# The additive mask of the last attention phase enters the scores by two matmuls of 64 rows each, in place of two of 128 rows

**Profile.** One profiled execution on the slowest core, in us unless ns is written; L12 is line 12 of the kernel. 1 busy time (PEld: TensorE's weight loads), 2 busy tenths in 40 slices (PEclk: granted clock), 3 DMA queues, 4 the chain that ended last, 5 costly groups with the idle time before them and its releaser, 6 DMA issues. The chain is left out here.

```text
span 1975.2 us, 52932 instructions
## 1 busy us (share of the span) xinstructions
PE 1752.9 (89%) x13247; PEld 1494.5 (76%) x13248; DVE 1389.3 (70%) x4484; ACT 1320.4 (67%) x3660; POOL 854.7 (43%) x2194
## 2 busy tenths in 40 slices
PE   5777679999997999979999999699999994788887
PEld 3444468888886999967888888588888883677776
DVE  5777658878876888866887887588888885233332
ACT  4444368888884777757888887588888883333343
POOL 1222044554541222224555453467877776133232
PEclk9999779999998999988999999899999997899999
DMA  8980000000000000000000000001111110111110
GB/s 233 391 345 0 1 14 12 12 13 12 12 11 2 0 0 0 0 1 1 0 0 0 0 0 1 21 24 28 34 32 31 32 33 31 30 35 33 33 33 21
DMA packets 76443, 74.60 MB, mean 38 GB/s; under 512 B 33077, under 2 KB 61896, under 8 KB 76368
## 3 DMA queue, kind: packets, MB, share of 16 engines
q1 hardware_dynamic: 71760, 64.85, 10.2%
q0 software_dynamic: 4320, 8.53, 1.2%
q10 hardware_dynamic: 288, 0.34, 0.1%
HBM read 30.02 MB, written 44.12 MB: 38 GB/s over the span
## 5 line engine op out<-in xcount | busy, mean ns | idle before, releaser
L1039 PE MATMUL xa_ps_o<-xa_vb,xa_pt 128*128 128x96 f32 x2048 | 246.6, 274 | 0.0
L1039 PEld LDWEIGHTS xa_ps_o<-xa_vb,xa_pt 128*128 128x128 f32 x2048 | 239.4, 192 | 0.1
L884 ACT ACTIVATE xa_pt<-xa_ps_pt 128x512 f32<-128x512 f32 x256 | 139.1, 595 | 96.5 <-PE xa_ps_pt L958 96.5
L1206 PE MATMUL ffn_ps_h<-ffn_xdt,w1t 128*128 128x128 f32 x1536 | 184.4, 276 | 0.4 <-ACT ffn_xdt L1172 0.4
L1287 DVE TENSOR_TENSOR exp_hg<-exp_silu,exp_ps_u 128x256 f32<-128x256 f32 x142 | 59.8, 421 | 174.0 <-ACT exp_silu L1272 174.0
L696 DVE TENSOR_REDUCE xa_mx<-xa_ps_s 128x8 f32<-128x512 f32 x256 | 164.9, 686 | 22.5 <-PE xa_ps_s L974 19.0
L1206 PEld LDWEIGHTS ffn_ps_h<-ffn_xdt,w1t 128*128 128x128 f32 x1536 | 178.9, 194 | 0.7 <-ACT ffn_xdt L1172 0.7
L848 POOL TENSOR_TENSOR xa_km<-xa_kt,const_sb 128x256 f32<-128x256 f32 x256 | 152.6, 617 | 36.5 <-ACT xa_kt L897 28.7
L702 DVE TENSOR_TENSOR xa_pr<-xa_ps_s,xa_mx 128x512 f32<-128x512 f32 x256 | 163.6, 680 | 0.2
L974 PE MATMUL xa_ps_s<-xa_km,xa_qm 64*128 64x256 f32 x1024 | 149.0, 410 | 4.0 <-POOL xa_km L848 4.0
L878 ACT ACTIVATE xa_pr<-xa_pr 128x512 f32<-128x512 f32 x256 | 147.2, 622 | 3.7 <-DVE xa_pr L702 0.8
(11 more groups left out here) (273 smaller groups left out, 4708.4 us busy)
## 6 DMA issues: line engine op xcount, KB each, us to landing
x_sorted<-no_row SPq DMA_DIRECT2D x1, 34320.0 KB, 91.2
xa_cn<-in_ctx_dram SPq DMA_DIRECT2D x128, 64.0 KB, 1.8
exp_xg<-x_sorted SPq DMA_DIRECT2D x71, 66.0 KB, 1.8
w1e<-in_L_ffn_w_dram SPq DMA_DIRECT2D x1, 4096.0 KB, 14.4
xa_mi<-in_mask_BxSxS_ik_dram SPq DMA_DIRECT2D x128, 32.0 KB, 2.2
out_dram<-exp_y,exp_token POOLq DMA_INDIRECT x71, 2.3
x_sorted<-x_sb,place POOLq DMA_INDIRECT x64, 2.4
x_sb<-in_x_dram SPq DMA_DIRECT2D x1, 512.0 KB, 5.2
```

Source lines behind the costliest of these rows:

```text
L884: nc.scalar.activation(pt[:, 512 * hf:512 * hf + 512], ps_pt[hf][:, :], ACT.Copy).then_inc(s["pt_sb"], 1)
L1039: last = nc.tensor.matmul(ps_o[:, 2 * VW * g:2 * VW * g + av_w], pt[:, P * g:P * g + P], vb[(r + 1) % RING][:, 2 * VW * g:2 * VW * g + av_ ...
L1206: last = nc.tensor.matmul(ps_h[c][:, 0:P], k.w1t[:, j, c, :], xdt[:, :, j:j + S], start=j == 0, stop=j == 2)
```

**Timings so far.**

| | us |
|---|---|
| median of 3 runs | 1973.05 (1969.74 to 1973.36) |
| profiled execution, its own time | 1976.97 |
| span of its instructions | 1975.2 |
| fifth phase in it | about 1242 to 1640 |
| of that, the loop at an even pace | 1270 to 1638 |

**Task.**

```python
q = jnp.einsum('bsd,hdk->bhsk', query, Wq) / scale
k = jnp.einsum('bsd,hdk->bhsk', key, Wk) / scale
v = jnp.einsum('bsd,hdk->bhsk', value, Wv)
scores = jnp.einsum('bhsk,bhtk->bhst', q, k)
scores = jnp.where(mask[:, None, :, :] == 0, jnp.float32(-1000000000.0), scores)
attn = jax.nn.softmax(scores, axis=-1)
out = jnp.einsum('bhst,bhtk->bhsk', attn, v)
...
x = x + _L1_xattn_ref(_layernorm(x), ctx_1024, ctx_1024, mask_BxSxS2_ik1, ...)
```

**Change tried.** A new bf16 tile `twice`, 128 rows by 128 columns, is filled once at the start of the phase by two copies on VectorE: rows 0 to 63 hold two 64 x 64 identities side by side, and so do rows 64 to 127. The mask matmul of bank 0 takes rows 0 to 63 of `twice` as stationary and rows 0 to 63 of mb as moving operand, that of bank 1 rows 64 to 127 of both. Each still writes 128 x 512 values; since the two halves of mb are equal, the result is the same. The waits, the DMAs, the write of mb and the scores' own matmuls stay as they are.

```diff
@@ softmax_attention, tiles @@
         if masked:
             mi = sb("mi", [P, 2, S], I32)
             mb = sb("mb", [P, 2, S], BF16)
+            twice = sb("twice", [P, 2, S], BF16)
@@ VectorE, ahead of the loop @@
                 last.then_inc(s["consts"], 1)
+                if masked:
+                    for h2 in range(2):
+                        rows = slice(S * h2, S * h2 + S)
+                        nc.vector.tensor_copy(twice[rows, :, :], k.const[rows, C_ID + S * h2:C_ID + S * h2 + S].unsqueeze(1)
+                                              .broadcast_to([S, 2, S]))
@@ TensorE, scores of t+3 @@
                             for hf in range(2):
-                                nc.tensor.matmul(ps_s[:, hf, :].rearrange("p (g c) -> p g c", g=4), k.identb[:, :],
-                                                 mb[:, :, :].rearrange("p b c -> p (b c)").unsqueeze(1).broadcast_to([P, 4, P]),
+                                rows = slice(HALF * hf, HALF * hf + HALF)
+                                nc.tensor.matmul(ps_s[:, hf, :].rearrange("p (g c) -> p g c", g=4),
+                                                 twice[rows, :, :].rearrange("p h c -> p (h c)"),
+                                                 mb[rows, :, :].rearrange("p b c -> p (b c)").unsqueeze(1).broadcast_to([S, 4, P]),
                                                  start=True, stop=False)
```

**Outcome.** Change in run time: -0.5%.

The changed kernel takes 1963.03 us (median of 6 runs, 1962.09 to 1964.59), the kernel before 1973.20 on the same chip (6 runs, 1969.74 to 1976.20): 0.995, with a 95% interval of 0.9938 to 0.9962, or 7.5 to 12.2 us less. The profiled executions are further apart, 1976.97 and 1962.37 of own time.

The account below looks back on a forecast made before the run. TensorE bounds early turns; late, time passes from engine to engine. 3.5 + 3.5 + 1.3 + 1.4 + 1.5 - 0.35 = 10.9, rounded to 10.5, from 1973.05 gives 1962.5 us; own range 1958.5 to 1966, chance 0.52.

Parts of the forecast that it names:

- The block: TensorE's stretch in each turn from product L1039 through the mask to the scores' transposes: 3.06 us against 3.35, 0.29 less.
- the pair in turns: Rival, chance 0.15: the two mask matmuls run one after the other, a block saves 0.07, kernel 1970.8 us.
- the emptied array: Rival, chance 0.05: each change between row halves empties the array, block 3.56 us, 0.21 more, kernel 1981.
- the dearer pair of 0.28: Estimate from a skill page's 3.07x for four row tiles: mask pair 0.28 in place of 0.22, kernel near 1965.
- the reading by which no turn would get shorter: Skill page: emptying PSUM may be the bound; for all turns that leaves only the casts' 0.35, kernel 1973.4.
- Early turns: Twelve tiles, 1270 to 1340: TensorE alone sets the pace, each gives 0.29, turns of 5.54 us, 3.5 in all.
- Late turns: 32 tiles from 1394.68 to 1593.38: time passes between engines, three blocks of 0.29 in eight turns count, 3.5 us.
- Between and end: Nine tiles from 1340 to 1394.68 give half, 1.3 us; the last eight, from 1593.38, give 1.4.
- The first three turns: Start of the fifth phase: one chain, the block counts in full, about 0.6 in two at half clock: 1.5 us.
- The casts: Two casts added ahead of the loop, which all engines wait for: 0.35 us longer on the path.
- every turn gives its block: Rival, chance 0.10: no engine is full, so 61 turns give 0.29 each, 18.8 us in all, kernel 1954.
- the slower write: Rival, chance 0.14: earlier TensorE moves more mask writes into km, some 25 late turns lose 0.23 each, kernel 1968.

**Why the prediction was right, and where it was off.**

**The block** was put at 3.06 and is 3.05, each part within 0.02: entry 1.86 (1.88), pair 0.23 (0.22), scores 0.96 (0.96). Of the ends for the pair, the lower held: the second copy cost 0.21, and half of the edit alone gave 0.09. With that the rivals of the pair in turns and of the emptied array fall, and so do the dearer pair of 0.28 and the reading by which no turn would get shorter.

**Early turns** were to be 5.54. They alternate between 5.69 and 5.53, 5.61 in the mean, and twelve of them give 2.64 us, not 3.5. What the step left out is the next chain. Its room was read from VectorE's 0.60 us of wait for TensorE's product. But the chain passes through that very product, so this wait is part of it and no room. The room stood at its other end, in the early turn of before that the prediction read:

```profile
1303.18 1.19 POOL L848 TENSOR_TENSOR xa_km<-xa_kt,const_sb 128x256 f32<-128x256 f32 x2
```

km ends at 1304.37, 0.10 before the mask at 1304.47; where TensorE waits for it, 0.055 lie between. So the chain, which takes two turns, had only 0.05 us of room. VectorE and GpSimd of after, in the tile ahead of the mask at 1298.15:

```profile
1292.57 0.26 DVE L716 RECIPROCAL xa_ri<-xa_ps_o 128x16 f32<-128x16 f32 x1 [0.45 <-PE xa_ps_o L1047]
...
1294.02 0.18 DVE L380 BATCH_NORM_AGGREGATE xa_ln_mv<-xa_ln_st 128x2 f32<-128x6 f32 x1
...
1294.28 0.19 POOL L387 TENSOR_TENSOR xa_ln_ve<-xa_ln_mv,xa_ln_eps 128x1 f32<-128x1 f32 x1 [1.44 <-DVE xa_ln_mv L380]
...
1296.91 1.19 POOL L854 TENSOR_TENSOR xa_km<-xa_kt,const_sb 128x256 f32<-128x256 f32 x2
```

The product's end releases L716, L380 closes the layer norm's sums, GpSimd runs on to km, which ends at 1298.10, and the mask's matmul follows at 1298.15. Every second turn TensorE waits some 0.16 us for it. The kernel without mask matmuls shows the same chain, with a wait of 0.20 at 1297.60; the pair written twice, at 5.74, is above it.

**Late turns** were to give three blocks of 0.29 in eight, 0.87 us a cycle and 3.5 in all. They gave 1.38 and 5.32. The step that failed is the size of a block on this path, more than the count. The prediction's own path from 1463.58 can be laid beside the same one of after, which starts at 1453.42. The rows stand in the earlier trace rows, but for that of L1039, from the timeline of before:

```profile
1467.65 1.92 PE L1039 MATMUL xa_ps_o<-xa_vb,xa_pt 128*128 128x96 f32 x16
```

The path of after:

```profile
1453.42 0.39 PE L975 MATMUL xa_ps_s<-xa_mb,xa_twice 64*128 64x512 bf16 x2 [0.87 <-POOL xa_km L854]
...
1457.09 1.92 PE L1047 MATMUL xa_ps_o<-xa_vb,xa_pt 128*128 128x96 f32 x16
...
1459.05 0.26 DVE L716 RECIPROCAL xa_ri<-xa_ps_o 128x16 f32<-128x16 f32 x1 [0.72 <-PE xa_ps_o L1047]
...
1460.88 0.18 DVE L380 BATCH_NORM_AGGREGATE xa_ln_mv<-xa_ln_st 128x2 f32<-128x6 f32 x1
...
1461.15 0.18 POOL L387 TENSOR_TENSOR xa_ln_ve<-xa_ln_mv,xa_ln_eps 128x1 f32<-128x1 f32 x1 [0.89 <-DVE xa_ln_mv L380]
...
1463.79 1.19 POOL L854 TENSOR_TENSOR xa_km<-xa_kt,const_sb 128x256 f32<-128x256 f32 x2
...
1465.31 0.39 PE L975 MATMUL xa_ps_s<-xa_mb,xa_twice 64*128 64x512 bf16 x2 [0.71 <-POOL xa_km L854]
```

Two turns take 11.89 us, 12.30 before. From L716 on the steps are as long as they were (6.26 and 6.27); all of the gain lies between mask and product, 3.67 in place of 4.07. That is 0.40, not 0.29, since the change moved the entry of the 64-row matmuls (0.09 and the load) ahead of the mask, and there TensorE waits for km anyway. The block's price was summed as if all of it lay on the path. The turn from 1475.88, which the prediction gave to TensorE alone, gained 0.25 and not 0.29: after the change its end waits for km too.

The gains of the eight turns (0.29, 0.26, 0.24, 0.17, 0.25, 0.15, 0, 0) look spread, but by pairs of turns they are 0.56, 0.41, 0.40 and 0.00: three blocks of 0.40, and 0.16 more in the first pair. Other runs have the same three pairs. From the kernel before to that with one bank in the new form they give 0.11, 0.10, 0.10 and 0.00, and the second copy of the pair costs 0.36, 0.21, 0.20 and nothing. So the first pair has an extra 0.15 or so in two of the three comparisons. In these two the write of mb in it goes from 0.68 or 0.67 us to 0.23; in the third it is 0.68 and 0.67. The extra thus goes with the shorter write; no run held that one write alone. Where ScalarE holds the write at 0.40 throughout, the total is much the same (1.28), but on other turns, so there the three pairs don't hold.

**Between and end** gave 0.73 (1.3) and 1.47 (1.4). **The first three turns** gave 1.14 (1.5), which says little: they take 15.80 to 18.47 us in the runs, with the clock. **The casts** came out at 0.46 on the path (0.35): VectorE's timeline of after, in which L683 is the one that L677 was.

```profile
1239.78 0.45 DVE L680 CAST xa_twice<-const_sb 64x128 bf16<-64x128 f32 x2
1240.24 0.23 DVE L683 CAST xa_route_tri<-const_sb 128x128 bf16<-128x128 f32 x1
```

So the median fits to 0.5 us, and the sum of 10.9 even meets the phase's 11.31 - 0.46, but that is luck, by errors that cancel: early turns 0.9, the stretch between 0.6 and the first three turns 0.4 too high, late turns 1.8 too low. **Of the rivals**, "every turn gives its block" is refuted by waits that grew to 12.5 us, and the slower write by its own rows: in the late loop the earlier TensorE did not push it into km, the writes of a cycle got shorter (3.65 to 2.99 us). In the early turns a write grew from 0.57 to 0.60, off the path.

**What to carry to other kernels.**

Price a change in pieces, by the side of the next wait on which each piece lies: what lands ahead of a wait that is there anyway costs nothing, and what is saved behind it counts in full. A neighbour's wait for the engine that you make faster is no room if the chain passes through that engine; follow the chain until it comes back, read the room where it ends, and divide by the turns that it took. Where an engine waits for several semaphores, the one that comes last belongs last, if the order of the others has a price.

**What the runs showed of the chip.**

- Two bf16 matmuls of 64 rows and 512 columns, on the two halves of the rows and into two banks, start 0.003 to 0.006 us apart, and a pair costs 0.21 to 0.23 us where two of 128 rows took 0.43; one such matmul behind a 128-row one saves 0.09. The two that run at once needn't have the same operand type: in the kernel with one bank, the fp32 scores start 0.007 to 0.008 us after the bf16 mask matmul. That these lie on different halves is inferred.
- VectorE's write of mb takes 0.08 us longer than what is left of GpSimd's km instruction, 0.22 at least and 0.68 at most. When the write is first, km's pair takes 0.05 longer. ScalarE's write takes 0.40 in all 64 tiles.
- In the loop, TensorE starts 0.33 to 0.34 us after km's end when three more waits stand behind that for km, and 0.15 after it when km's is last; in the tiles that are written out it is 0.06 and 0.15. Why the last order is slower there is open; no run took the waits apart.
